# Moving layer-norm statistics, two down products and one u in a pipelined attention and expert kernel

### What does this kernel compute?

```python
h = layernorm(x) * (1 + ca) + sa                 # "h"; statistics of x
u1 = layer_norm(h) * ln1_w + ln1_b               # statistics of h
Q, K, V = elu(u1 @ q_w.T + q_b) + 1, elu(u1 @ k_w.T + k_b) + 1, u1 @ v_w.T + v_b
x1 = h + causal_linear_attn(Q, K, V) @ o_w.T + o_b
y2 = gelu(layer_norm(x1) @ f1_w.T + f1_b) @ f2_w.T + f2_b      # the MLP
X = x + ga * (x1 + y2)                           # "X"
h2 = layernorm(X) * (1 + cb) + sb                # statistics of X
# 16 experts of 64 hidden units (top 4 by group-limited routing) and a shared one
out = X + gb * (sum_e comb_e * ((silu(h2 @ w1_e.T) * (h2 @ w3_e.T)) @ w2_e.T) + shared(h2))
```

### What was edited?

Four things. The statistics of h of step m go from the end of an iteration into the MLP slot, and their power to slot 9 behind that of X (except in the first iteration, where c is None). The second half of X's sums goes from slot 9 to slot 8, and its aggregate in front of the hidden product of slot 9. The down product of unit 5 goes from slot 7 into the MLP slot, beside that of unit 4. In the first iteration u of the third step is done in slot 9 as a whole, and its h in slots 11 and at the end. Besides, the low part of u2 (half 0) goes ahead of one hidden product in slot 5.

```diff
@@ down_units(c, n)
             if n < MLP_SLOT:
                 return {3: (0,), 4: (1, 2), 5: (3,)}.get(n, ())
+            if c != LAST and n <= MLP_SLOT + 1:
+                return (4, 5) if n == MLP_SLOT else ()
             return (n - 2,)
@@ POOL, iteration
                     if s is not None and n == 9:
                         inv_std("X", s)
+                        if m is not None and c is not None:
+                            inv_std("h", m)
...
-                if m is not None:
+                if m is not None and c is None:
                     inv_std("h", m)
@@ DVE
-            def m_u(m, halves=(0, 1)):
+            def m_u(m):
...
-                for q in halves:
+                for q in range(2):
@@ DVE, iteration, slot 6
                         if c is not None and m is not None:
                             m_h(m, 0)
                             m_h(m, 1)
+                            p_stats(m, 0)
+                            p_stats(m, 1)
@@ DVE, iteration
                     if c is not None and 1 <= n < 2 * ALLU:
                         c_gu(c, n)
+                    if s is not None and n == 8:
+                        a_stats3(s, 1)
+                    if s is not None and n == 9:
+                        aggregate("X", s)
...
                     if s is not None and n == 5:
                         a_u2hi(s, 0)
+                        a_u2lo(s, 0)
                     if c is not None and (LATE if c != LAST else LATE + 1) <= n < 2 * ALLU:
                         c_hidden(c, n)
                     for link in links:
                         a_route(s, link)
-                    if s is not None and n == 9:
-                        a_stats3(s, 1)
-                        aggregate("X", s)
...
-                    if c is None and n == MLP_SLOT:
-                        m_u(m, (0,))
...
                     if s is not None and n == 5:
-                        a_u2lo(s, 0)
                         a_u2hi(s, 1)
                         a_u2lo(s, 1)
...
                     if c is None and n == 9:
-                        m_u(m, (1,))
-                        m_h(m, 0)
+                        m_u(m)
...
                     if c is None and n == 11:
...
-                        m_h(m, 1)
+                        m_h(m, 0)
...
-                if m is not None:
+                if m is not None and c is None:
+                    m_h(m, 1)
                     p_stats(m, 0)
                     p_stats(m, 1)
```

### Where does the old version spend its time?

The page is one execution under the profiler, slowest core; times in us unless marked ns, Lnnn a source line. Parts: engine busy times, 40 slices in busy tenths (PEclk is TensorE's granted clock), DMA queues, the critical chain, the costliest instruction groups (busy, mean ns, idle before and its releaser), DMA issues.

```text
span 664.2 us, 8704 instructions
## 1 busy us (share of the span) xinstructions
PE 609.5 (92%) x2624; PEld 397.2 (60%) x2624; DVE 483.5 (73%) x1635; ACT 288.9 (43%) x499; POOL 168.3 (25%) x202
## 2 busy tenths in 40 slices
PE   6669799989998999989999899989999898989997
PEld 4445666656655666656666656556666565656564
DVE  6889978678876878677885778778854678167554
ACT  4504635542474345542455444642455332532331
POOL 2446323421252023410243113510260202210000
PEclk9758779999999999989999999999999899899999
DMA  8210053100721047000641027110631017100451
GB/s 228 50 32 1 33 164 125 32 16 12 243 86 32 17 134 203 17 16 21 195 138 33 17 77 221 41 32 17 193 112 33 16 36 227 44 32 16 148 158 33
DMA packets 51135, 54.46 MB, mean 82 GB/s; under 512 B 6352, under 2 KB 32912, under 8 KB 51088
## 3 DMA queue, kind: packets, MB, share of 16 engines
q1 hardware_dynamic: 51088, 53.90, 26.6%
HBM read 44.96 MB, written 4.72 MB: 75 GB/s over the span
## 4 chain that ended last, share of the span: by engine, by line
PE 62%; DVE 13%; ACT 10%; POOL 7%; issue 4%; POOLq 0%; DVEq 0%; ACTq 0%
PE psCY L581 15%; PE psAB L385 8%; PE psR L523 7%; PE psAB L386 7%; PE psAB L387 7%; ACT un L702 3%; POOL rstd_X L891 2%; PE psR L539 2%; PE psR L485 2%; PE psCY L387 2%; POOL rstd_h L891 2%; PE psCY L386 2%; PE psCY L385 2%; PE psP L428 2%; DVE st_h L991 1%
## 5 line engine op out<-in xcount | busy, mean ns | idle before, releaser
L581 PE MATMUL psCY<-hid,w 128*128 128x512 f32 (+1 forms) x288 | 149.6, 612 | 0.9 <-DVE hid L1240 0.8
L800 ACT ACTIVATE g<-psAB 128x512 f32<-128x512 f32 x128 | 76.0, 594 | 154.0 <-PE psAB L387 151.4
L1231 DVE TENSOR_TENSOR gu<-g,cbuf 128x512 f32<-128x512 f32 x104 | 71.2, 685 | 88.5 <-ACT g L800 88.1
L385 PE MATMUL psAB<-h_h,w_h 128*128 128x512 f32 x200 | 113.6, 568 | 5.1 <-ACT g L800 5.1
L386 PE MATMUL psAB<-h_h,w_l 128*128 128x512 f32 x200 | 80.3, 401 | 0.0
L387 PE MATMUL psAB<-h_l,w_h 128*128 128x512 f32 x200 | 80.2, 401 | 0.0
L523 PE MATMUL psR<-gf,f 128*128 128x512 f32 x128 | 64.0, 591 | 0.0
L581 PEld LDWEIGHTS psCY<-hid,w 128*128 128x128 f32 (+1 forms) x288 | 50.2, 190 | 22.9 <-issue 13.2
L758 ACT ACTIVATE gf<-psAB,f1bias 128x512 f32<-128x512 f32 x64 | 43.1, 686 | 39.9 <-PE psAB L387 33.4
L385 PEld LDWEIGHTS psAB<-h_h,w_h 128*128 128x128 f32 x200 | 38.9, 195 | 36.0 <-issue 21.7
L918 POOL TENSOR_TENSOR h_l<-h2T,h_h 128x512 fp32r<-128x512 f32 x16 | 20.6, 1286 | 123.9 <-ACT h_h L777 123.9
(11 more groups left out here) (218 smaller groups left out, 1166.6 us busy)
## 6 DMA issues: line engine op xcount, KB each, us to landing
cbuf<-comb_rows SPq DMA_DIRECT2D x256, 128.0 KB, 3.0
xa<-in_x SPq DMA_DIRECT2D x16, 256.0 KB, 3.4
xb<-in_x SPq DMA_DIRECT2D x16, 256.0 KB, 5.1
Xo<-X SPq DMA_DIRECT2D x8, 512.0 KB, 3.9
out<-o SPq DMA_DIRECT2D x16, 256.0 KB, 2.3
X<-in_w1T SPq DMA_DIRECT2D x1, 512.0 KB, 4.9
Xo<-in_w3T SPq DMA_DIRECT2D x1, 512.0 KB, 5.7
w<-in_w2T SPq DMA_DIRECT2D x1, 512.0 KB, 6.4
```

The lines of the kernel that those rows point to most:

```text
L385: pe.matmul(out, w_h, x_h, start=start, stop=False)
L581: pe.matmul(psY[:, :], w2[rows, uu, :], hid[rows, (2 * ALLU * c + n) % HIDS, :], start=(n % ALLU == 0), stop=(n % ALLU == ALLU - 1)).then_ ...
L800: act.activation(g[:, n % 2, :], psA[:, :], ACT.Silu).then_inc(silu_done, 1)
L1231: dve.tensor_tensor(gu[:, n % LATE, :], g[:, n % 2, :], cbuf[:, (UNITS * q + uu) % RING, :], ALU.mult).then_inc(gc_ready, 1)
```

### How long did it take before?

| what | value |
|---|---|
| median of 3 runs | 661.65 us (661.4 to 666.07) |
| the profiled execution, its own time | 666.23 us |
| its span | 664.2 us |
| PE busy | 609.5 us (92%) |
| DVE busy | 483.5 us (73%) |
| ACT busy | 288.9 us (43%) |
| POOL busy | 168.3 us (25%) |
| granted TensorE clock, mean | 0.956 |
| chain that ended last | PE 62%, DVE 13%, ACT 10%, POOL 7%, issue 4% |
| of it, L891 (the power) for X and for h | 2% and 2% |

### Faster or slower?

The kernel now needs 2.7% less time.

| kernel | median us (lowest to highest, runs) | ratio to before, 95% interval |
|---|---|---|
| before | 662.34 (661.4 to 666.07, 4) | |
| changed | 645.23 (643.74 to 645.7, 4) | 0.9728, 0.9686 to 0.9769 |

What follows compares the result with a forecast made beforehand. TensorE, busy 92% of the span, was taken as the bound, with only its gaps to win. Head 5 to 9, X 5, down product at most 2, less 1 lost, were summed as 9 to 15 us; 10.5 taken: 651.0 us (645.5 to 657.0).

Steps and rivals of the forecast that it cites:

- The step that failed: In slot 9, X's aggregate ahead of one hidden product (0.69 us) starts X's transposes about 0.7 us earlier, 5 us in seven steps.
- the sum: Gains at the step's head, X and the second down product, less the first iteration's loss: 9 to 15 us.
- The head of a step: Statistics of h moved into the MLP slot end TensorE's 1.02 us wait: 1.0 to 1.8 us in five steps, 5 to 9 us.
- The second down product: In the MLP slot it fills TensorE's 0.37 us wait on the gelu: at most 0.3 us a step, 2 us.
- The loss of 1 us in the first iteration: Half of h, about 1.1 us, moves to the first iteration's end, in front of the statistics: 1 us lost.
- The way to the slower side: DVE, with X's statistics first, delays hidden products 1.5 us in each of seven steps and TensorE waits: about 668 us.
- The cut from the sum: Not every gap closes fully, so 10.5 us was taken from the 9 to 15 us.

### Why was the prediction right in direction and too small?

The forecast was 651.0 us (645.5 to 657.0), a gain of 10.5 us; measured were 645.2 us, a gain of 17.1 us.

**The main cause.** The order on DVE that brings X's aggregate in front of one hidden product made most of the difference. With that order alone the kernel took 650.8 us against 663.2 us (12.4 us); the changed kernel without it took 660.1 us against 645.2 us (14.9 us of the 17.1 us). In a step it is worth 1.23 us, 8.6 us in seven. The rest of the 12.4 and the 14.9 us goes with TensorE's clock, which with this order stays up behind X's transposes. Without it the clock is granted at half there (1.2 and not 2.4 GHz) in three to seven of the seven steps of a profiled execution, at 0.9 to 1.6 us each.

**The step that failed: X's transposes would start "about 0.7 us earlier", 5 us in seven steps.** That was the hidden product's 0.69 us only. With the order alone TensorE's stall in front of them fell by 1.21 us, from 1.56 to 0.35 us, in seven steps 8.5 us. The timeline before, and then that of the changed kernel:

```profile
360.84 0.69 DVE L1222 TENSOR_TENSOR hid<-psAB,g 64x512 f32<-64x512 f32 x1 [0.46 <-ACT g L802]
...
363.79 0.64 DVE L996 BATCH_NORM_AGGREGATE mv_X<-st_X 128x2 f32<-128x6 f32 x8
...
364.51 0.56 POOL L888 TENSOR_TENSOR ve_X<-mv_X,eps 128x8 f32<-128x8 f32 x1 [10.42 <-DVE mv_X L996]
```

```profile
350.71 0.69 DVE L1226 TENSOR_TENSOR hid<-psAB,g 64x512 f32<-64x512 f32 x1
...
352.82 0.64 DVE L1000 BATCH_NORM_AGGREGATE mv_X<-st_X 128x2 f32<-128x6 f32 x8
...
353.53 0.20 POOL L890 TENSOR_TENSOR ve_X<-mv_X,eps 128x8 f32<-128x8 f32 x1 [9.21 <-DVE mv_X L1000]
```

From the start of the shared expert's hidden product to the end of the aggregate DVE takes 3.59 us before (360.84 to 364.43) and 2.75 us after (350.71 to 353.46), 0.84 us less. That is the hidden product and 0.15 us more: before, the aggregate begins 0.03 us after the sums it needs have ended, while after, a product stands between the two, and it and the aggregate each begin some 0.08 us before the operation ahead has ended. Besides, POOL's first operation on X (`ve_X`) takes 0.20 and not 0.56 us, since it does not meet the product with two SBUF inputs any more. The two make 1.20 us.

**The clock was left out of the sum altogether.** That it counts is shown: with the down product moved alone every step has a half-clock stretch behind X's transposes, and idle matmuls put into the stall there took away all seven in the profiled execution, and 6.0 us. X's order alone gave 12.4 us, 3.8 us more than its 8.6 us by steps. In the whole change the clock's part is smaller and not measured by itself. By the steps alone the change is 5 x 1.24 (head) + 7 x 1.23 (X) + 7 x 0.2 (down product) = 16.2 us, which leaves 0.9 us of the 17.1 us; with the interval of the ratio (15.3 to 20.8 us) it can be nothing or up to 4.6 us. The two profiled executions differ by 20.5 us, of which three stretches at up to 1.6 us make some 5 us, but the one profiled before took 666.23 us, more than any of the four that were timed (661.4 to 666.07 us). So of what the forecast was short by, X's path has the most, 8.6 in place of 5 us.

**The head of a step was right by the steps.** Forecast 1.0 to 1.8 us in five steps, 5 to 9 us; with the statistics of h moved alone a step is 1.24 us shorter, 6.2 us in five, and TensorE's 1.02 us stall in them is gone. The kernel took 659.0 us against 663.2 us, so the medians show 4.2 us of it (2.1 to 5.6 us); where the rest went is open, the clock is likely.

**The second down product was too high as a gain of its own.** Forecast 2 us. Moved alone it made the kernel no faster (665.2 us, ratio 1.0021, 0.9997 to 1.0045). What TensorE saves in the MLP slot it waits for in front of X's transposes (2.00 in place of 1.56 us), and with the longer stall the clock is at half in all seven steps of the profiled execution. With that stall filled the step is 75.46 us against 75.66 us, so 0.2 us, 1.4 us in seven, is what it is worth once the clock stays up.

**The loss of 1 us in the first iteration does not show.** With that part undone the changed kernel took 643.8 us (643.7 to 646.6) against 645.2 us (643.7 to 645.7), at the same ratio to before (0.9730 and 0.9728), and from the second step to the seventh the traces agree within 0.2 us. The changed kernel does have a stall of 1.09 us behind the first iteration that the other has not, but it is no later by the second step.

**The way to the slower side did not open.** It was to open if DVE delayed the hidden products by 1.5 us in each of seven steps and TensorE waited for them. The hidden product of slot 9 comes 1.3 us later on DVE (2.77 us behind the start of the shared expert's, 1.45 us before), and no matmul waits for it: with X's order alone the one stall of TensorE in those slots is the 0.35 us in front of the transposes, beside the 0.3 us between their halves that every kernel has. The 668 us named for this case do not follow from its own numbers: 7 x 1.5 = 10.5 us on top of 661.65 us are 672 us, unless some of the gains are set against them.

**The cut from the sum.** The sum was 9 to 15 us and was lowered to 10.5 us because "Not every gap closes fully". The parts add up without the clock: 1.24 + 1.23 + 0.2 = 2.67 us a step, and the changed kernel has 75.66 - 73.00 = 2.66 us. The early low part of u2 was not tried by itself; nothing is left for it. There was nothing to take off: by these parts the sum is 16.2 us.

### What carries over to other kernels?

Where a short chain over three engines ends in a stall of the bottleneck, move work from its front even by one operation, and count it by the whole chain, with what its small operations meet on the engine beside them. Work moved into an earlier gap of the bottleneck gives little or nothing if a later stall of it is set by another engine: here that stall grew from 1.56 to 2.00 us. And look at the granted clock just behind each repeated stall of TensorE: steps that differ by 1.6 us in an otherwise regular kernel are worth a look there.

### What did the runs show of the hardware?

TensorE's clock was granted at half in a stretch just behind X's transposes where TensorE had stood 1.56 us (in three of seven steps, in the kernel before and with the statistics of h moved alone) or 2.00 us (in all seven, with the down product alone and in the changed kernel without X's order), on top of a short wait of 0.3 us between the two halves of the transposes. Where the stall was 0.35, 0.47 or 0.78 us there was none. In the timeline the four transposes of the second half run into it: "PE L416 MATMUL ... x8" lasts 2.09 us there as one group in the changed kernel without X's order. The Trainium skill, "TensorE: Matmul & The Clock Gate", Part 1, has the two levels and says that the gate follows how busy the engine has lately been; these runs agree, with the clock at 0.79 over 8 us with the stall and 1.00 with idle matmuls in it.

POOL's add of eight numbers a partition (`ve`) took 0.20 to 0.26 us in the kernel before, and 0.55 to 0.56 us in all 14 cases in which it began 0.16 us after a DVE product of 128x512 with both inputs in SBUF (0.66 us) had begun; it then ended about 0.06 us after that product. With X's order alone the seven of X met the hidden product instead, which has one input in PSUM, and took 0.20 us. A short DVE operation does not do it: in five cases it began 0.04 us after the last of the operations of `u` (two inputs in SBUF, 0.39 us), took 0.20 us and ended 0.15 us before that operation. The Trainium skill, "SBUF — State Buffer", section "SBUF: two separate sides", says that DVE operations with two SBUF inputs and GpSimd operations that read SBUF exclude each other at a shared pair of ports. The traces agree for the product of 128x512, with 0.36 us for one such meeting, here on the chain that the whole step waited for; for the short operation of `u` they show no such wait.
